# One TensorE tile form (64 rows by 32 columns) for the products and sums of a recommendation tower

## The diff under test

Each product of a unit becomes four matmuls of 64 rows by 32 columns, and each sum becomes two matmuls of 64 rows by 32 columns, one for the lower and one for the upper half of the partitions, into two banks; the order of the rows of z follows. A group of eight sum matmuls (two units) comes after every two units, where eight (four units) came after every four, and it belongs to the round two before. Transposes have two banks and are issued in pairs from the second tile on; the MLP steps are done two at a time, at units 7, 13, 19 and 25 of the next tile. The PSUM for it comes from the main products, which have two pairs of banks instead of three. The result is stored tile by tile. Parts that only rename or lay out constants on the host are cut.

```diff
@@ -32,23 +32,23 @@
 NUNIT = len(UNITS)
 FIRST_OF_DUO = [min(u for u, mq in enumerate(UNITS) if m in mq or (mq[0] == mq[1] == m - 1)) for m in range(DUOS)]
 FINAL_OF_DUO = [max(u for u, mq in enumerate(UNITS) if m in mq or (mq[0] == mq[1] == m - 1)) for m in range(DUOS)]
-ROUND = 4
+ROUND = 2
 ROUNDS = NUNIT // ROUND
-ROUNDS_KT = ROUNDS // KTILES
+HALF_ROUNDS = ROUNDS // 2
 W_PARTS = [(a, min(a + 16, NUNIT)) for a in (0, 1, 3, 6, 10, 15, 21)] + [(a, a + 20) for a in (28, 48, 68, 88, 108)]
 W_PARTS = [(a, b) for (a, _), (b, _) in zip(W_PARTS, W_PARTS[1:] + [(NUNIT, 0)])]
-MAIN = 3
+MAIN = 2
 P_SLOTS = 8
-LAG = 4
+LAG = 2
 E_SLOTS = 24
 G_SLOTS = 8
 LEAD = 6
 
 
 def z_row(u, x, upper):
-    kt, c = divmod(2 * u + x, 64)
+    half, c = divmod(2 * u + x, P)
     s, g = divmod(c, 4)
-    return kt * P + 32 * g + 2 * s + upper
+    return (2 * half + upper) * P + 32 * g + s
 
 
 def w1_rows():
@@ -67,33 +67,42 @@
     return rows
 
 
+MLP_AT = {7: (0, 1), 13: (2, 3), 19: (4, 5), 25: (6,)}
+
+
 def order_events():
 
 
     due = {}
     for t in range(TILES):
         for j in range(DUOS):
-            m = DUOS - 1 - j
+            first = FIRST_OF_DUO[DUOS - 1 - j] if t == 0 else FIRST_OF_DUO[DUOS - 1 - j // 2 * 2]
             lead = LEAD if t else (1 if j > 6 else 0)
-            at = t * NUNIT + FIRST_OF_DUO[m] - lead
+            at = t * NUNIT + first - lead
             if t and j < 4:
-                at -= 2 * (3 - j)
-            due.setdefault(max(at, 0), []).append(("duo", t, m))
+                at -= 2 * (3 - j // 2 * 2)
+            if t:
+                at -= at % 2
+            due.setdefault(max(at, 0), []).append(("duo", t, DUOS - 1 - j))
     ev = []
     for t in range(TILES):
         for u in range(NUNIT):
             ev += due.get(t * NUNIT + u, [])
             ev.append(("unit", t, u))
-            if u % ROUND == LAG - 1:
-                r = t * ROUNDS + u // ROUND - 1
+            if u % ROUND == ROUND - 1:
+                r = t * ROUNDS + u // ROUND - LAG
                 if r >= 0:
-                    ev.append(("reduce", r // ROUNDS, r % ROUNDS))
-                    if r % ROUNDS_KT == ROUNDS_KT - 1:
-                        ev.append(("z", r // ROUNDS, r % ROUNDS // ROUNDS_KT))
-            elif t and u % 4 == 1 and LAG < u < 4 * MLP_STEPS + 5:
-                ev.append(("mlp", t - 1, (u - 5) // 4))
-    ev += [("reduce", TILES - 1, ROUNDS - 1), ("z", TILES - 1, KTILES - 1)]
+                    ev += order_reduce(r)
+                if t:
+                    ev += [("mlp", t - 1, n) for n in MLP_AT.get(u, ())]
+    for r in range(TILES * ROUNDS - LAG, TILES * ROUNDS):
+        ev += order_reduce(r)
     return ev + [("mlp", TILES - 1, n) for n in range(MLP_STEPS)]
+
+
+def order_reduce(r):
+    t, r = divmod(r, ROUNDS)
+    return [("reduce", t, r)] + ([("z", t, r // HALF_ROUNDS)] if r % HALF_ROUNDS == HALF_ROUNDS - 1 else [])
 
 
 EVENTS = order_events()
...
@@ -117,15 +126,15 @@
 
         const_sb = sb("const_sb", [P, const.shape[1]])
         ident = const_sb[:, 0:P]
-        sel = const_sb[:, P:P + 62]
-        ctx_sel = const_sb[0:CTX, P + 62:].rearrange("p (g n) -> p g n", n=32)
+        sel = const_sb[:, P:P + 63]
+        ctx_sel = const_sb[:, P + 63:].rearrange("p (g n) -> p g n", n=32)
         idx = sb("idx", [P, TILES, FIELDS * SUBS], I32)
         emb = sb("emb", [P, G_SLOTS, SUBS, P])
         e_t = sb("e_t", [P, E_SLOTS, TILE])
         w_sb = sb("w_sb", [P, NUNIT, P])
         prod = sb("prod", [P, 2 * P_SLOTS, TILE])
-        ctx_y = sb("ctx_y", [33, BATCH])
-        ctx_sb, y_sb = ctx_y[0:CTX, :], ctx_y[32:33, :]
+        ctx_sb = sb("ctx_sb", [P, BATCH])
+        y_sb = sb("y_sb", [1, TILE])
         z_sb = sb("z_sb", [P, KTILES, TILE])
         h1 = sb("h1", [P, HID1 // P, TILE])
         h2 = sb("h2", [P, HID2 // P, TILE])
@@ -136,8 +145,8 @@
         b2_sb = sb("b2_sb", [P, HID2 // P])
 
         main_ps = stack.enter_context(nc.psum_tensor("main_ps", [P, 2 * MAIN, TILE], F32))
-        z_ps = stack.enter_context(nc.psum_tensor("z_ps", [P, TILE], F32))
-        x_ps = stack.enter_context(nc.psum_tensor("x_ps", [P, TILE], F32))
+        z_ps = stack.enter_context(nc.psum_tensor("z_ps", [P, 2, TILE], F32))
+        x_ps = stack.enter_context(nc.psum_tensor("x_ps", [P, 2, TILE], F32))
 
         const_in = sem("const_in")
         mlp_in = sem("mlp_in")
@@ -162,8 +171,11 @@
             s = duo_number(t, m) % E_SLOTS
             return e_t[:, s:s + n, :]
 
+        def x_bank(event):
+            return x_ps[:, EVICTED[event] % 2, :]
+
         def mlp_bank(t, n):
-            return main_ps[:, n, :] if t == TILES - 1 and n < 2 * MAIN else x_ps[:, :]
+            return x_bank(("mlp", t, n)) if t < TILES - 1 or n in (4, 5) else main_ps[:, n % 6, :]
 
         @block.gpsimd
         def _(pool):
...
@@ -203,21 +215,22 @@
                 sp.dma_start(dst[:, :, :], src).then_inc(mlp_in, 16)
             for dst, src in ((w3_sb, w3), (b1_sb, b1), (b2_sb, b2)):
                 sp.dma_start(dst[:, :], src).then_inc(mlp_in, 16)
-            sp.wait_ge(evicted, EVICTED["mlp", TILES - 1, MLP_STEPS - 1])
-            sp.dma_start(out, y_sb[:, :]).then_inc(y_out, 16)
-            sp.wait_ge(y_out, 16)
+            for t in range(TILES):
+                sp.wait_ge(evicted, EVICTED["mlp", t, MLP_STEPS - 1])
+                sp.dma_start(out[:, t * TILE:(t + 1) * TILE], y_sb[:, :]).then_inc(y_out, 16)
+            sp.wait_ge(y_out, 16 * TILES)
 
         @block.tensor
         def _(pe):
             def transpose_duo(t, m):
                 n = duo_number(t, m)
                 pe.wait_ge(gathered[n % G_SLOTS], GATHERS * (n // G_SLOTS + 1))
-                before = EVICTED["duo", t, m] - 1
-                if before:
+                bank, before = x_bank(("duo", t, m)), EVICTED["duo", t, m] - 2
+                if before > 0:
 
                     pe.wait_ge(evicted, before)
                 for s in range(SUBS):
-                    last = nc.tensor.transpose(x_ps[:, s * P:(s + 1) * P], emb[:, n % G_SLOTS, s, :], ident)
+                    last = nc.tensor.transpose(bank[:, s * P:(s + 1) * P], emb[:, n % G_SLOTS, s, :], ident)
                 last.then_inc(transposed, 1)
 
             def main_products(t, u):
@@ -234,35 +247,43 @@
                     pe.wait_ge(products, done)
                 slot = 2 * ((NUNIT * t + u) % MAIN)
                 even, odd = (e_duo(t, m + 1), e_duo(t, m)) if m == q else (e_duo(t, m), e_duo(t, m))
-                nc.tensor.matmul(main_ps[:, slot, :], w_sb[LOW, u, :], even[LOW, 0, :], start=True, stop=True)
-                nc.tensor.matmul(main_ps[:, slot + 1, :], w_sb[UP, u, :], odd[UP, 0, :], start=True, stop=True)\
-                  .then_inc(mains, 1)
+                for g in range(4):
+                    cols = slice(32 * g, 32 * g + 32)
+                    nc.tensor.matmul(main_ps[cols, slot, :], w_sb[LOW, u, cols], even[LOW, 0, :], start=True, stop=True)
+                    last = nc.tensor.matmul(main_ps[cols, slot + 1, :], w_sb[UP, u, cols], odd[UP, 0, :],
+                                            start=True, stop=True)
+                last.then_inc(mains, 1)
 
             def reduce_round(t, r):
-                kt = r // ROUNDS_KT
-                if r % ROUNDS_KT == 0 and KTILES * t + kt > 0:
-                    pe.wait_ge(z_out, KTILES * t + kt)
+                half, k = divmod(r, HALF_ROUNDS)
+                if k == 0 and 2 * t + half > 0:
+                    pe.wait_ge(z_out, 2 * (2 * t + half))
                 pe.wait_ge(products, NUNIT * t + ROUND * (r + 1))
                 if r == ROUNDS - 1 and t == 0:
                     pe.wait_ge(ctx_in, 16)
-                for k in range(2 * ROUND):
-                    c = 2 * ROUND * (r % ROUNDS_KT) + k
-                    s, g = divmod(c, 4)
-                    last = nc.tensor.matmul(z_ps[32 * g:32 * g + 32, :], sel[:, 30 - 2 * s:62 - 2 * s],
-                                            prod[:, (2 * (NUNIT * t + ROUND * r) + k) % (2 * P_SLOTS), :], start=(s == 0), stop=(s == 15 and r < ROUNDS - 1))
+                for g in range(4):
+                    chunk = prod[:, (2 * (NUNIT * t + ROUND * r) + g) % (2 * P_SLOTS), :]
+                    cols = slice(32 * g, 32 * g + 32)
+                    for x, rows in enumerate((LOW, UP)):
+                        last = nc.tensor.matmul(z_ps[cols, x, :], sel[rows, 31 - k:63 - k], chunk[rows, :],
+                                                start=(k == 0), stop=(k == HALF_ROUNDS - 1 and half == 0))
                 if r == ROUNDS - 1:
                     for g in range(4):
-                        last = nc.tensor.matmul(z_ps[32 * g:32 * g + 32, :], ctx_sel[:, g, :],
-                                                ctx_sb[:, t * TILE:(t + 1) * TILE], start=False, stop=True)
+                        cols = slice(32 * g, 32 * g + 32)
+                        for x, rows in enumerate((LOW, UP)):
```

(50 more changed lines are left out.)

## The program it belongs to

```python
e = jnp.stack([tbl_0[ids[:, 0]], ..., tbl_31[ids[:, 31]]], axis=1)     # 2048 x 32 x 64
p, q = e[:, ids_x, :], e[:, ids_y, :]                                  # the 496 pairs
pw = jnp.einsum('bpi,pij->bpj', p, w)
z = jnp.einsum('bpj,bpj->bp', pw, q)
h = jnp.concatenate([z, dense_ctx], axis=1)                            # 2048 x 512
h = jnp.maximum(h @ W_top1 + b_top1, 0.0)                              # 512
h = jnp.maximum(h @ W_top2 + b_top2, 0.0)                              # 256
y = h @ W_top3                                                         # 1
```

## Baseline

| | before |
|---|---|
| time, median of 3 runs | 1143.78 us (1140.03 to 1143.81) |
| profiled execution, its own time | 1142.42 us |
| span of the profiled execution | 1140.6 us |
| TensorE (PE) busy | 897.7 us (79%), 4592 matmul instructions |
| TensorE weight loads (PEld) busy | 304.2 us (27%), 4592 instructions |
| VectorE (DVE) busy | 600.5 us (53%), 512 instructions |
| ScalarE (ACT) busy | 67.4 us (6%) |
| GpSimd (POOL) busy | 483.3 us (42%) |
| mean granted TensorE clock | 0.913 of full speed |

### One profiled run, no edit

How to read it: one execution, slowest core, us unless ns; L and a number is a source line. 1 busy time by engine, 2 the same in 40 slices (tenths; PEclk the granted TensorE clock), 3 DMA queues, 4 the chain that set the end, 5 groups by cost and what they waited for, 6 DMA issues and landing times.

```text
span 1140.6 us, 11138 instructions
## 1 busy us (share of the span) xinstructions
PE 897.7 (79%) x4592; PEld 304.2 (27%) x4592; DVE 600.5 (53%) x512; ACT 67.4 (6%) x109; POOL 483.3 (42%) x516
## 2 busy tenths in 40 slices
PE   0210369899993799999993799899994699999999
PEld 0100113232330233332331233332331233333333
DVE  0000036677762254677772354677771344788880
ACT  0000000000000001000000010000000010000001
POOL 6777545543246653543246653543246651000000
PEclk9865669999996799999997799999997799999999
DMA  9211000000000100000000100000001000000000
GB/s 322 96 26 26 19 16 22 18 16 15 10 17 22 24 19 13 19 16 14 10 16 22 24 20 13 20 15 14 10 14 24 22 19 6 1 1 1 1 1 0
DMA packets 19348, 28.05 MB, mean 25 GB/s; under 512 B 8913, under 2 KB 9681, under 8 KB 18513
## 3 DMA queue, kind: packets, MB, share of 16 engines
q0 software_dynamic: 16384, 16.81, 6.5%
q1 hardware_dynamic: 2914, 10.53, 2.6%
HBM read 27.30 MB, written 0.01 MB: 24 GB/s over the span
## 4 chain that ended last, share of the span: by engine, by line
PE 68%; another core or an unknown queue 14%; issue 13%; DVE 4%; ACT 1%; DVEq 0%
PE main_ps L237 36%; PE z_ps L251 19%; PE x_ps L284 7%; DVE prod L309 4%; PE x_ps L220 2%; PE main_ps L284 2%; PE main_ps L238 1%; ACT e_t L320 1%; ACT ctx_y L339 0%; ACT h L337 0%; PE z_ps L255 0%; ACT L320 0%; DVEq L111 0%; DVEq L306 0%
## 5 line engine op out<-in xcount | busy, mean ns | idle before, releaser
L309 DVE TENSOR_TENSOR prod<-main_ps,e_t 128x1024 f32<-128x1024 f32 x512 | 600.5, 1219 | 512.1 <-PE main_ps L238 267.8
L184 POOL DMA_INDIRECT emb<-in_tbl,idx x512 | 483.1, 944 | 461.9 <-PE x_ps L220 256.5
L237 PE MATMUL main_ps<-e_t,w_sb 64*128 64x512 f32 x1024 | 515.6, 629 | 177.0 <-issue 101.5
L238 PE MATMUL main_ps<-e_t,w_sb 64*128 64x512 f32 x1024 | 516.1, 629 | 0.0
L237 PEld LDWEIGHTS main_ps<-e_t,w_sb 64*128 64x128 f32 x1024 | 176.5, 190 | 466.2 <-issue 280.1
L251 PE MATMUL z_ps<-prod,const_sb 128*32 128x512 f32 x2048 | 255.4, 618 | 0.3 <-DVE prod L309 0.3
L238 PEld LDWEIGHTS main_ps<-e_t,w_sb 64*128 64x128 f32 x1024 | 176.2, 190 | 1.7 <-issue 1.7
L251 PEld LDWEIGHTS z_ps<-prod,const_sb 128*32 128x32 f32 x2048 | 54.6, 111 | 183.2 <-issue 142.6
L320 ACT ACTIVATE e_t<-x_ps 128x512 f32<-128x512 f32 x64 | 38.2, 597 | 667.8 <-PE x_ps L220 369.2
L220 PE MATMUL x_ps<-const_sb,emb 128*128 128x128 f32 x256 | 43.8, 296 | 41.4 <-DMA emb<-in_tbl,idx 26.0
L284 PE MATMUL x_ps<-z_sb,w_sb 128*128 128x512 f32 x96 | 51.4, 685 | 21.8 <-ACT e_t L320 13.6
(11 more groups left out here) (10 smaller groups left out, 11.8 us busy)
## 6 DMA issues: line engine op xcount, KB each, us to landing
emb<-in_tbl,idx POOLq DMA_INDIRECT x512
w_sb<-in_w SPq DMA_DIRECT2D x5, 1280.0 KB
w_sb<-in_w SPq DMA_DIRECT2D x1, 1024.0 KB
w_sb<-in_w SPq DMA_DIRECT2D x1, 512.0 KB
w_sb<-in_w SPq DMA_DIRECT2D x1, 448.0 KB
w_sb<-in_w SPq DMA_DIRECT2D x1, 384.0 KB
w_sb<-in_w SPq DMA_DIRECT2D x1, 320.0 KB
w_sb<-in_w SPq DMA_DIRECT2D x1, 256.0 KB, 3.3
```

What stands on the lines that cost most here:

```text
L184: pool.indirect_dma_start(out=emb[:, n % G_SLOTS, s, odd * EMBED:(odd + 1) * EMBED], out_offset=None, in_=tables[f], in_offset=bass.Indire ...
L237: nc.tensor.matmul(main_ps[:, slot, :], w_sb[LOW, u, :], even[LOW, 0, :], start=True, stop=True)
L238: nc.tensor.matmul(main_ps[:, slot + 1, :], w_sb[UP, u, :], odd[UP, 0, :], start=True, stop=True)\
L309: nc.vector.tensor_tensor(prod[:, s:s + 2, :], main_ps[:, slot:slot + 2, :], e_q, ALU.mult)\
```

## Forecast, written ahead of the run

TensorE was taken as the limit in the third and fourth tiles, VectorE close behind. Savings of 42 and 9 us (51) less 15 us of stall, stated as net about 38, gave 1105 us, 8 times in 10 between 1065 and 1150.

## Timing with the edit

The kernel now needs 26.4% more time.

The changed kernel took 1444.61 us (median; 1442.01 to 1445.43) beside 1142.70 us for the kernel before: a ratio of 1.264, 95% interval 1.263 to 1.266. It is 302 us slower.

What follows compares the result with a forecast made beforehand.

Steps and rivals of the forecast that it cites:

- what TensorE gains when nothing else holds it: TensorE, the limit in the third and fourth tiles: one matmul form removes about 42 us over 128 cycles.
- the edges between products and sums: TensorE changing between 64x128 and 128x32 tiles: about 0.2 + 0.13 = 0.33 us per four units, expected to go.
- the fewer banks: Main banks, two pairs instead of three, VectorE close behind: some 0.03 us of stall per unit, 15 us over 512.
- 51 less 15: Whole kernel: 42 us from edges and 9 us from pairs, less 15 us of stall; stated net about 38 us.
- The strongest way named for a slower end: TensorE passes stretched to 0.50 us by starting eight matmuls: 107 us over 1536 passes, about 1205 us; slower 0.17.
- the unknown waits (14% of the chain) and of issue (13%): Chain, nearly all while gathers run: claimed untouched, though in the first tile they can swallow part of TensorE's gain.
- 9 us of gain: Transposes and MLP steps in pairs: halve some 90 further changes of form at about 0.2 us each, 9 us.

## Looking back

### Why the prediction was wrong

The forecast was 1105 us; it came to 1444.61.

- Right: what TensorE gains when nothing else holds it. The step said that equal forms remove the edges between products and sums (0.33 us per four units) and make a unit 1.29 us, and that the fewer banks cost 0.03 us per unit, with a net gain of some 38 us over four tiles (its own terms, 51 less 15, give 36). After the last gather the changed kernel does two units in 2.58 and 2.75 us in turn, so the edges are gone and some 0.04 us per unit are lost again; without gathers the third tile took 204.68 us instead of 214.44, 9.8 us less, which would be 39 us over four such tiles.
- Right: the eight small matmuls of a pass fit side by side. The strongest way named for a slower end, a pass stretched by starting eight matmuls (107 us more; added to 1105 that is 1212, not 1205), did not happen: passes start 0.43 us apart.
- Wrong, and the whole of the loss: the step that said of the unknown waits (14% of the chain) and of issue (13%) "the change does not touch them". They were noted as lying where gathers run, and weren't asked what they are. While GpSimd gathers with indirect DMAs, TensorE starts few instructions, whatever each does: about 9 to 14 per us over the 9 us in which a burst of eight gathers acts, and 4 to 6 per us over the 19 us of a burst of 16, against 33 to 35 per us when it is free and has that many. The kernel before needs about 11 per us, and so hardly felt the short bursts. Its waits lie in the long ones: in its chain of work, unknown waits and issue make up 81% of the time from 592 to 640 us, around the burst of 24 ahead of the third tile, and 2% of that from 416 to 592 us, where most bursts have eight. The change touches both sides of this.
- First, it makes 48 instructions of a unit where there were 16 (32 instead of 8 for the products, 16 instead of 8 for the sums), 25,632 in all instead of 9,184. This is the main cause. With the old forms, banks and order, and only the matmuls cut into shorter ones so that there are as many instructions, the kernel took 1404.17 us, 1.237 times the kernel before, though four units after the last gather took 5.67 us instead of 5.49, which would be 23 of the 269 us added. The new forms with transposes one by one took 1372.78 us, 1.211 times.
- Second, the pairs of transposes free two buffers at a time, so that 16 gathers run on end instead of 8. By themselves, in the kernel before, they took it to 1270.11 us, 1.120 times; in the new forms they raise 1.211 to 1.264. The prediction counted them, with the MLP steps in pairs, as 9 us of gain.
- So the gathers of a tile cost 160 us instead of 42 (third tile with them and without: 365.00 and 204.68 us; before, 256.69 and 214.44 us). Not every tile lost as much: from VectorE's first instruction of a tile to that of the next, and in the last tile to VectorE's last, the four took 59, 103, 108 and 18 us longer than before, and the first began 15 us later. The first tile has single transposes, and most gathers of the last run before it starts.
- Not the cause: the two pairs of main banks and the shorter lag. Without the gathers of the last three tiles the changed kernel took 981.96 us and the kernel before 1002.63 (one run each), and the kernel with cut matmuls lost as much with three pairs and the old lag. Nor the clock, which falls as a consequence: in the slow stretches its mean was 0.78 to 0.80 of 2.4 GHz, but in a burst of 16 it was still at 1.00 when TensorE started only 3.0 instructions per us, and it fell to 1.2 GHz after TensorE had stood idle between single matmuls. With transposes one by one, the clock's mean over the whole new kernel was 0.985 in the profiled run, above the 0.913 of the kernel before, and the time was still 1.211 times.

What stays open is where the instructions are held up. The 100 packets of the instruction queue took 1.04 us each on average, and the 36 of the kernel before 1.06 us. The Trainium skill, in "Runtime: NRT & Kernel Launch", section "Instruction fetch mechanics", says that an engine's instructions are refilled in blocks of 16 KiB, 256 instructions, and that this is mostly hidden. The trace agrees on the block (1.64 MB in 100 packets, 25,632 instructions of TensorE in them), and between bursts on "hidden" (35 instructions per us); whether the refill is what lags in a burst, no run here tries. The trace speaks against it: the packets are no longer than before, and in the slow stretch of 19 us from 642 us on no instruction packet moved at all, while TensorE worked off 106 instructions. The packet before it started at 635.5 us, the next at 661.8, and between them TensorE started 259 instructions, about one block: it slowed within a block. The changed kernel's DMA queues in that stretch (packets, MB, share):

```profile
q0 software_dynamic: 411, 0.42, 9.5%
```

The gathers' queue is the only one.

That the number of instructions counts, rather than the bytes of weights, is borne out, since cutting the batch columns loads the same products' weights four times over and streams the columns once, while the new form loads the weights once and streams the columns four times over, with much the same loss. Weight loads and matmuls can't be told apart by these runs, because each matmul brings one.

### What to carry to other kernels

Count the instructions per unit of work as well as the columns: a form that splits one matmul into four can cost little or nothing while TensorE runs alone and add a fifth to a quarter to the kernel's time when GpSimd gathers beside it. Where the chain shows unknown waits and "issue" in the same stretches as another engine's DMAs, ask what they ration before calling them untouched. And what frees buffers in pairs sends transfers in bursts twice as long, which here cost the kernel before 12% by itself.

### What the hardware showed that I had not expected

- Indirect gathers at only 0.09 to 0.17 of the DMA engines' time cut the instructions that TensorE starts from 35 per us to 3. The effect sets in within 5 us of the first gather of a burst and ends some 5 us after the last. It deepens as the burst goes on: in steps of 5 us TensorE started 22.4, 6.2, 3.0 and 2.6 instructions per us in a burst of 16, and 6.6 in the second step of a burst of eight. So a burst of 16 begins like one of eight and then goes on into its worst part.
- Other engines stand with it. In the kernel before, in a burst of 24, the transposes of a duo are done at 609 us and ScalarE, with nothing else to do, copies them 17 us later. VectorE resumes in the same microsecond, and GpSimd, idle from 621.5 us, starts the gathers into the buffer that those transposes freed only at 626.63 us. So what is held up isn't TensorE's instructions alone. TensorE's timeline and then that of the others:

```profile
608.37 0.66 PE L220 MATMUL x_ps<-const_sb,emb 128*128 128x128 f32 x4
```

```profile
625.85 4.63 DVE L309 TENSOR_TENSOR prod<-main_ps,e_t 128x1024 f32<-128x1024 f32 x4 [8.04 <-remote]
625.89 0.60 ACT L320 ACTIVATE e_t<-x_ps 128x512 f32<-128x512 f32 x1 [22.78 <-remote]
626.63 0.94 POOL L184 DMA_INDIRECT emb<-in_tbl,idx  x1 [5.13 <-remote]
```
